# Who copies the turned keys and queries, and how the second attention starts

**Profile.** One profiled execution on the slowest core, in us unless ns is written; L12 is line 12 of the kernel. 1 busy time (PEld: TensorE's weight loads), 2 busy tenths in 40 slices (PEclk: granted clock), 3 DMA queues, 4 the chain that ended last, 5 costly groups with the idle time before them and its releaser, 6 DMA issues. The chain is left out here.

```text
span 2217.5 us, 38421 instructions
## 1 busy us (share of the span) xinstructions
PE 1799.8 (81%) x12161; PEld 1093.2 (49%) x12162; DVE 1569.2 (71%) x3459; ACT 1385.3 (62%) x2644; POOL 584.2 (26%) x617
## 2 busy tenths in 40 slices
PE   4588888888888887867899998798883699999990
PEld 2355555555555554533234333333233588888870
DVE  3599899999899998756766667666736555555547
ACT  1398889898889899933666666666661233333333
POOL 5232324242424241131111221211111233333320
PEclk9699999899999999988999999998995799999995
DMA  1221212121212121012111134434346411111116
GB/s 53 67 77 39 78 36 80 37 80 37 79 37 79 37 69 46 25 40 61 35 49 35 58 99 131 144 120 129 120 134 257 171 47 47 47 45 45 41 35 230
DMA packets 142985, 170.62 MB, mean 77 GB/s; under 512 B 27233, under 2 KB 123698, under 8 KB 140786
## 3 DMA queue, kind: packets, MB, share of 16 engines
q1 hardware_dynamic: 135010, 149.59, 21.9%
q0 software_dynamic: 6816, 18.62, 2.7%
q10 hardware_dynamic: 1008, 0.54, 0.1%
HBM read 104.55 MB, written 64.09 MB: 76 GB/s over the span
## 5 line engine op out<-in xcount | busy, mean ns | idle before, releaser
L1291 DVE TENSOR_REDUCE NM<-sP 128x1 f32<-128x512 f32 x512 | 332.5, 684 | 181.0 <-PE sP L1169 178.4
L1101 ACT ACTIVATE PT<-tP 128x512 f32<-128x512 f32 x512 | 286.5, 602 | 202.1 <-PE tP L1180 201.2
L475 ACT ACTIVATE YZ<-YZ,gsc 128x512 f32<-128x512 f32 (+3 forms) x512 | 294.3, 616 | 0.0
L1555 ACT ACTIVATE H<-hP,B1T 128x256 f32<-128x256 f32 (+1 forms) x312 | 121.3, 454 | 255.7 <-PE hP L1635 204.5
L459 ACT ACTIVATE XL<-mP 128x512 f32<-128x512 f32 (+1 forms) x384 | 219.8, 573 | 95.8 <-PE mP L551 64.4
L722 DVE CUSTOM_DVE_ANT_0 YZ<-SeP,YZ 128x512 f32<-128x512 f32 (+3 forms) x512 | 242.0, 485 | 45.3 <-PE SeP L541 27.8
L540 PE MATMUL SeP<-SMV,SST 128*128 128x512 f16 (+3 forms) x512 | 157.3, 318 | 116.1 <-DVE mn L722 114.5
L467 ACT ACTIVATE PTa<-tPa 128x512 f32<-128x512 f32 (+1 forms) x384 | 222.4, 579 | 17.1 <-PE tPa L572 14.8
L1169 PE MATMUL sP<-STK,STQ 112*128 112x512 f16 x512 | 206.3, 405 | 29.6 <-DVE NM L1291 19.4
L1180 PE MATMUL tP<-STQ,STK 114*128 114x512 f16 x512 | 200.4, 396 | 25.7 <-ACT PT L1101 25.3
L566 PE MATMUL tPa<-ident,YZ 128*128 128x128 f32 x1280 | 217.3, 287 | 4.4 <-ACT PTa L467 3.6
(11 more groups left out here) (325 smaller groups left out, 3850.5 us busy)
## 6 DMA issues: line engine op xcount, KB each, us to landing
X<-in_L_ffn_W SPq DMA_DIRECT2D x32, 512.0 KB, 4.2
weight_planes<-X SPq DMA_DIRECT2D x64, 256.0 KB, 2.4
SST<-planes_a_scratch SPq DMA_DIRECT2D x384, 32.0 KB, 1.8
SMV<-planes_a_scratch SPq DMA_DIRECT2D x384, 32.0 KB, 1.8
planes_a_scratch<-HI SPq DMA_DIRECT2D x64, 128.0 KB, 1.7
planes_a_scratch<-LO SPq DMA_DIRECT2D x64, 128.0 KB, 1.8
Y<-results_scratch SPq DMA_DIRECT2D x16, 512.0 KB, 8.8
STQ<-planes_scratch SPq DMA_DIRECT2D x96, 64.0 KB, 2.6
```

The lines of the kernel that those rows point to most:

```text
L475: act.activation(w, w, ACT.Square, scale=gsc[:, b % 2, i, hh:hh + 1]).then_inc(hyp_ready, 1)
L1101: act.activation(PT[:, p % 4, par, kt, :], tP[x % 3][:, :], ACT.Exp).then_inc(exp_done, 1)
L1291: dve.tensor_reduce(NM[:, g % 2, col:col + 1], sP[n % 2][:, :], AX.X, ALU.max, negate=True).then_inc(max_done, 1)
```

**Starting point.**

| engine | busy us | share of the span |
|---|---|---|
| TensorE (PE) | 1799.8 | 81% |
| VectorE (DVE) | 1569.2 | 71% |
| ScalarE (ACT) | 1385.3 | 62% |
| GpSimd (POOL) | 584.2 | 26% |

**Reference program.**

```python
# first attention: 16 heads of 16 channels
qkv = (x @ Wqkv.T + bqkv).reshape(B, T, 3, H, D)
scores_euclid = einsum('bhtd,bhsd->bhts', q, k) / sqrt(D)
qn = q / max(norm(q), 1e-12) * safe_scale          # the same for kn
q_hyp, k_hyp = _expmap0(qn), _expmap0(kn)
inner = -q_hyp[..., :1] k_hyp[..., :1] + q_hyp[..., 1:] k_hyp[..., 1:]
dist = arccosh(max(-inner, 1 + 1e-6))
scores = (1 - alpha) * scores_euclid + alpha * (-(dist * dist) / curv_k)
attn = softmax(where(causal, scores, -inf)) * spike_mask
x = layernorm(x + (attn @ v) @ Wout.T + bout)
# second attention
h = layernorm(x, ln1_g, ln1_b)
q, k, v = h @ Wq, h @ Wk, h @ Wv
x = x + softmax(q @ k / sqrt(D)) @ v @ Wo
# mixture of 8 experts, the best 2 of each row
m = layernorm(x, ln2_g, ln2_b)
x = layernorm(x + x + moe_out(m))                  # residual sums as the program has them
```

**Change tried.** In the first attention, the copies of the pieces k and e out of PSUM are done by ScalarE (`act`) in every batch; before, ScalarE did those of batch 0 and VectorE (`dve`) those of batches 1 to 7. The copies of h stay where they were.

In the second attention, batch 0's queries and keys no longer go through `QF` and GpSimd: ScalarE writes the high plane from PSUM, and VectorE the low plane from PSUM and the high plane. The four pieces come in the order 0, 2, 1, 3, so that the first half of the heads is complete after two of them; its planes are stored by themselves, and ScalarE's queue issues six of the twelve loads of the first half. The pieces q of batch 1 are done in two parts, two slots apart. The third memset of `STK` writes pairs of float16 as float32 words (`SHIFT_PAIR` holds the pair).

```diff
@@ -479,7 +480,7 @@
                                 act.wait_ge(tp_full, 3 * (s - NYZ + 1))
                             act.activation(YZ[:, s % NYZ, :], XL[:, s % NXL, :], ACT.Square, bias=shiftr[:, :]).then_inc(y_ready, 1)
                         for kind, i, b in pieces(n, 1, "xkeh"):
-                            if b > 0:
+                            if b > 0 and kind not in "ke":
                                 continue
                             act.wait_ge(pb_full, nth[kind, i, b] + 1)
                             if kind == "x":
@@ -664,7 +665,7 @@
                                 dve.wait_ge(yr_full, g)
                             dve.tensor_copy(yT[:, :], avP[:, :]).then_inc(yt_out, 1)
                         for kind, i, b in pieces(n, 1, "xkehy"):
-                            if b == 0 and kind != "y":
+                            if kind in "ke" or b == 0 and kind != "y":
                                 continue
                             p = nth[kind, i, b]
                             dve.wait_ge(pb_full, p + 1)
@@ -843,6 +844,7 @@
             HALVES = 2 * B
             LOADS = 16 * 12
             SHIFT = 256.0
+            SHIFT_PAIR = struct.unpack("<f", struct.pack("<ee", SHIFT, SHIFT))[0]
             RT = NT // 2
 
             WQ = sb(ctx, "WQ", [P, CH, 3 * C])
@@ -898,6 +900,7 @@
             bank_out = sem("bank_out")
             bhi = sem("bhi")
             blo = sem("blo")
+            pl_first = sem("pl_first")
             pl_stored = sem("pl_stored")
             staged = [sem(f"staged{i}") for i in range(RING)]
             s_full = sem("s_full")
@@ -958,9 +961,19 @@
                 rows = FC // 2
                 return a["L0_ffn_W2"][e].rearrange("(k p) c -> p k c", p=P)[:, rows * half:rows * (half + 1), :], 2, at
 
-            USES = [("h", 0, -11, 0), ("h", 1, -11, 4), ("q", 0, -8, 1), ("q", 1, -8, 5), ("q", 2, -7, 1), ("q", 3, -7, 5),
+            def staging(k, par):
+
+                views = []
+                for jj, planes in [(0, (0, 0)), (1, (0, 1)), (2, (1, 0))]:
+                    q, key = [planes_d[k // 2 % 2, planes[qk], CH * qk + k % 2].rearrange("(hh r d) t -> r d hh t", r=2, d=D)[par]
+                              for qk in range(2)]
+                    views.append((64 * par + D * jj, q, key))
+                return views
+
+            USES = [("h", 0, -11, 0), ("h", 1, -11, 4), ("q", 0, -8, 1), ("q", 2, -8, 5), ("q", 1, -7, 1), ("q", 3, -7, 5),
                     ("v", 0, -2, 0), ("v", 1, -2, 4), ("y", 0, 18, 2), ("y", 1, 18, 6), ("w", 0, 19, 4), ("w", 1, 20, 0),
                     ("m", 0, 23, 0), ("m", 1, 23, 4), ("l", 0, 24, 7)]
+            QORDER = [0, 2, 1, 3]
             nth = {}
             for n in range(BEGIN, END):
                 for kind, i, step, t in USES:
@@ -1007,8 +1020,16 @@
                             for par in range(2):
                                 sp.dma_start(STQ[DEPTH:AUG, g // 2 % RING, par, p0:p0 + 2, :],
                                              shift_d[g % 2, :, TP * par:TP * par + TP, :].rearrange("r (q i) t -> r q (i t)", q=2)).then_inc(shifted[g % 2], 16)
+                        if n == slot(-7, 0):
+                            sp.wait_ge(blo, 2)
+                            sp.dma_start(planes_d[0, 0, 0:2 * CH:2].rearrange("u p t -> p u t"), HI[:, 0:2 * CH:2, :]).then_inc(pl_first, 16)
+                            sp.dma_start(planes_d[0, 1, 0:2 * CH:2].rearrange("u p t -> p u t"), LO[:, 0:2 * CH:2, :]).then_inc(pl_first, 16)
+                        if n == slot(-6, 0):
+                            sp.wait_ge(blo, 4)
+                            sp.dma_start(planes_d[0, 0, 1:2 * CH:2].rearrange("u p t -> p u t"), HI[:, 1:2 * CH:2, :]).then_inc(pl_stored, 16)
+                            sp.dma_start(planes_d[0, 1, 1:2 * CH:2].rearrange("u p t -> p u t"), LO[:, 1:2 * CH:2, :]).then_inc(pl_stored, 16)
                         b = at_batch(n, -6, 0)
-                        if b is not None:
+                        if b is not None and b >= 1:
                             if b >= 2:
                                 for k in (2 * b - 4, 2 * b - 3):
                                     sp.wait_ge(staged[k % RING], LOADS * (k // RING + 1))
@@ -1020,14 +1041,13 @@
                             b = k // 2
                             if k == 0:
                                 sp.wait_ge(stg_set, 4)
-                            sp.wait_ge(pl_stored, 32 * b + 32)
+                                sp.wait_ge(pl_first, 32)
+                            else:
+                                sp.wait_ge(pl_stored, 32 * b + 32)
                             if k >= RING:
                                 sp.wait_ge(t_full, HALF * TP * (k - RING + 1))
-                            for par in range(2):
-                                for jj, planes in [(0, (0, 0)), (1, (0, 1)), (2, (1, 0))]:
-                                    dst = 64 * par + D * jj
-                                    q, key = [planes_d[b % 2, planes[qk], CH * qk + k % 2].rearrange("(hh r d) t -> r d hh t", r=2, d=D)[par]
-                                              for qk in range(2)]
+                            for par in range(2 if k > 0 else 1):
+                                for dst, q, key in staging(k, par):
                                     sp.dma_start(STQ[dst:dst + D, k % RING, par, :, :], q).then_inc(staged[k % RING], 16)
                                     sp.dma_start(STK[dst:dst + D, k % RING, :, :], key).then_inc(staged[k % RING], 16)
                         b = at_batch(n, 21, 6)
@@ -1055,14 +1075,16 @@
                                                    ALU.mult, ALU.add).then_inc(xn1, 1)
                             if b == 0:
                                 pool.memset(STQ[:, :, :, :, :].rearrange("p g r q t -> p (g r q t)").bitcast(F32), 0.0).then_inc(stg_set, 1)
-                        for u in range(2 * CH):
-                            b = at_batch(n, -8 + u // 2, 4 + 3 * (u % 2))
-                            if b is not None:
-                                if u == 0 and b >= 1:
+                        for j, u in enumerate(QORDER):
+                            b = at_batch(n, -8 + j // 2, 4 + 3 * (j % 2))
+                            if b is not None and b >= 1:
+                                if j == 0:
+                                    if b == 1:
+                                        pool.wait_ge(pl_first, 32)
                                     pool.wait_ge(pl_stored, 32 * b)
                                 pool.wait_ge(bank_out, nth["q", u, b] + 1)
                                 pool.tensor_copy(HI[:, u, :], QF[:, u, :]).then_inc(bhi, 1)
-                                pool.wait_ge(bhi, 4 * b + u + 1)
+                                pool.wait_ge(bhi, 4 * b + j + 1)
                                 pool.tensor_tensor(LO[:, u, :], QF[:, u, :], HI[:, u, :], ALU.subtract).then_inc(blo, 1)
                         for half in range(2):
                             b = at_batch(n, 20, 4 * half)
@@ -1105,6 +1127,12 @@
                             if g >= 1:
                                 act.wait_ge(yr_full, g)
                             act.activation(yT[:, :], avP[:, :], ACT.Copy).then_inc(yt_out, 1)
+                        if n == slot(-3, 1):
+                            act.wait_ge(stg_set, 4)
+                            act.wait_ge(pl_first, 32)
+                            for dst, q, key in staging(0, 1):
+                                act.dma_start(STQ[dst:dst + D, 0, 1, :, :], q).then_inc(staged[0], 16)
+                                act.dma_start(STK[dst:dst + D, 0, :, :], key).then_inc(staged[0], 16)
                         b = at_batch(n, -14, 1)
                         if b is not None:
                             act.wait_ge(var1, b + 1)
@@ -1123,11 +1151,16 @@
                             if kind == "h":
                                 if u == 0:
                                     act.wait_ge(b_loaded, 144)
+                                if b == 1 and i == 0:
+                                    act.wait_ge(bank_out, nth["q", 3, 0] + 1)
                                 act.activation(hT[:, b % 2, i, :], src[:, :], ACT.Identity, scale=gcol[:, 0, i:i + 1],
                                                bias=gcol[:, 1, i:i + 1]).then_inc(bank_out, 1)
                             elif kind == "q":
-                                if b >= 1:
-                                    act.wait_ge(blo, 4 * (b - 1) + i + 1)
+                                if b == 0:
+                                    act.activation(HI[:, i, :], src[:, :], ACT.Copy,
+                                                   scale=float(D) ** -0.5 if i < CH else 1.0).then_inc(bhi, 1)
+                                    continue
+                                act.wait_ge(blo, 4 * (b - 1) + QORDER.index(i) + 1)
                                 act.activation(QF[:, i, :], src[:, :], ACT.Copy,
```

(16 more changed lines are left out.)

**Estimate beforehand.** The prediction took VectorE to bound the first attention's key and query turning, and waiting for loads to delay the second attention's first scores: 2214.9 - 14 - 6 = about 2195 us, 2186 to 2207 in 8 of 10 cases.

**After the run.** Run time went down by 0.7%.

After the change the kernel takes 2194.48 us, median of 5 runs (2190.94 to 2201.59), against 2214.87 us for the kernel before in the same series (2209.11 to 2215.45). The medians differ by 20.4 us; the ratio is 0.993 with a 95% interval of 0.991 to 0.995, which is 15.5 us, 11 to 20 by the interval. The profiled execution took 2192.88 us, its span is 2191.1 us.

A forecast was written before the change was run, and what follows sets the result against it.

The forecast's parts named there:

- Its size: First attention: 28 copies of 0.689 us, 19.3 us, leave VectorE; 14 us of them counted as gain.
- elsewhere ScalarE binds: First attention, rest of each batch: ScalarE bounds there, so moving copies off VectorE gains nothing.
- The copies' place: First attention: keys and queries are turned between 310 and 340 us, where GpSimd's burst of seven instructions falls.
- The way to a slower time: First attention: copies waiting for late transposes hold ScalarE 0.5 us each, about 2226 us; slower by over 0.2%, chance 0.05.
- The first scores: Head of second attention: data there near 998 us, first scores near 999.5 instead of 1005.63, a gain of 6 us.
- ScalarE, issuing six loads first: Head of second attention: ScalarE issues six loads before freeing the values' banks, so first scores come only near 999.5 us.
- The second attention then runs on at its old rate: Second attention after its first scores: rate unchanged, so the 6 us won at the head are kept.
- The sum: Whole kernel: 2214.9 - 14 - 6 = about 2195 us; faster by over 0.2% with chance 0.87.

**Why the prediction came out near, and which of its steps did not hold.**

**Main cause.** In the first attention VectorE bounded the stretch in which keys and scaled queries are turned, at 9.6 to 9.7 us of every 10, and 28 copies of 0.689 us left it. With this edit alone the kernel took 2199.52 us against 2211.39, ratio 0.9947 (0.9929 to 0.9964), 11.7 us less, more than half of the gain. With the edit and 28 useless additions on VectorE in the copies' place it took 2213.19 us, ratio 1.0008 (0.9995 to 1.0022): no gain. The rest came from the head of the second attention: with its edit alone the kernel took 2202.74 us, ratio 0.9962 (0.9947 to 0.9978), 8.4 us less. The Trainium skill's page "Perfetto Trace Analysis", section "Optimizing Scalar/DVE Operations", says that where VectorE is saturated it may pay to give work to ScalarE; the runs agree, with those 11.7 us.

**Its size.** The prediction counted 14 of the 19.3 us of copies; 11.7 were measured alone (8 to 16 by the interval, so that 14 is not excluded). That not all of it comes back was rightly expected. The reason given, that elsewhere ScalarE binds, was not tried by a run of its own; the traces fit it: between 60 and 900 us VectorE was busy 737 us and ScalarE 718 before, 729 and 744 after, so ScalarE is now the fuller of the two.

**The copies' place.** The prediction put the turned keys and queries between 310 and 340 us of the trace, going by a burst of GpSimd's work alone. It was right: the trace of the kernel before has one batch's four copies at 318.04, 326.09, 332.86 and 339.20.

**The way to a slower time**, as the prediction had it, was that ScalarE, in order, would stand before late transposes, 0.5 us for each copy. It did not: ScalarE's idle time before such copies was 6.8 us for the 4 copies of batch 0 before, and 6.8 us for all 32 after, at 606 ns for a copy.

**The first scores** of the second attention were expected 6 us earlier in their stage, near 999.5 us against 1005.63; they came 5.8 us earlier (27.7 us after the second attention's first DMA instead of 33.5). The reason given holds in half. TensorE does pass the value matmuls ahead of the scores, and these are now what the scores follow. But that ScalarE, issuing six loads first, would hold up the banks for them is wrong: they were issued by 981.3 us, and ScalarE then stood until 982.51 for TensorE's transposes, which followed GpSimd's normalized rows of batch 1 (979.53, 2.17 us long). These rows set the values' time. How much of the 5.8 us each part of the new head brought (the planes straight from PSUM, the first half stored by itself, the loads on two queues, the shorter memset) was not separated.

**"The second attention then runs on at its old rate"** is the step that failed. From the first scores to the first shift row (VectorE's low part of `NMR` of the first two pairs of heads) it took 24.4 us before, 23.5 and 23.6 in the two runs that left the second attention as it was, and 18.9 in the whole change and with the second attention's edit alone. The prediction gave the divided pieces of batch 1's queries and keys, which TensorE now does in two parts between the first scores, no term. With the whole change but these pieces undivided the stretch took 22.0 us. Most of the rest is TensorE's clock, granted at 0.50 (1.2 GHz) for the first piece before, which took 3.62 us for four matmuls, and at 1.00 (2.4 GHz) with the new head, where the same piece undivided took 1.88. How much of the 5 us the end sees is not settled: the second attention's edit alone gained 8.4 us (4.9 to 11.7), with the first scores 5.8 us earlier, and the undivided pieces cost no time that could be measured. In the traces the gain lasts to the last scores: from the first of them it took 606.6 to 610.4 us with the second attention as it was, and 600.6 and 603.5 with the new one.

**The sum.** The prediction's 14 + 6 = 20 us stands against 20.4 between the medians, but against 15.5 by the ratio, 11 to 20 by its interval; that it met the median within 1 us is in part luck. Alone, the first attention's edit gained 11.7 us where 14 were counted, and the second attention's 8.4 where 6 were, as a term of up to 5 us was missing; that the two misses nearly cancel is luck too.

**What to carry to other kernels.**

Read the busy share in short stretches, not over the stage. Over 840 us of the first attention VectorE was busy for 737 us and ScalarE for 718, nearly alike; but in the 30 us of a batch out of which the work was moved, VectorE was idle for 1.1 us and ScalarE for 7.2. The move brought 0.6 us for each us moved (11.7 of 19.3). To test that an engine's time was the cause, put useless work of the same length back on it and leave the move as it is; look at what that work really took. Where a pipeline starts, look also at what lies between the first results: a piece of 1.9 us between scores of 0.4 us stops the engine behind them, and here TensorE, having waited for its loads, began them at the lower clock.

**What the runs showed of the hardware.**

- The third memset of `STK` (32 partitions, the same bytes) took 5.18 us as 6144 float16 and 2.62 us as 3072 float32 words that hold the pair. In the changed kernel it ends on VectorE at 972.98 us, and the first low plane starts there at 973.01.
- ScalarE's mean time for one and the same operation differs between executions: a logarithm of 128x512 took 644 ns in the mean before and 641 with the second attention's edit alone, 655 with the first attention's edit alone, 665 with the whole change, 649 with the whole change but undivided pieces, and 632 with VectorE kept busy (60 to 900 us). The 665 and 649 are of the same code in the first attention, so the edit does not explain all of it; why was not tried.
- A VectorE addition of 128x512 with two SBUF inputs took 0.69 us, or 0.98 to 1.67 us where a GpSimd cast or subtraction had begun before it and ran on for 0.4 us or more; then it ended 0.54 to 0.56 us after GpSimd's instruction, 13 times of 13 (the kernel with 28 useless additions on VectorE).
- Executions of one kernel differ more than three in a row show: the kernel before took 2214.87 to 2215.45 us in its first three runs, and 2204.98 to 2219.19 in 28 others.
